# First stage of a Mamba + MoE layer on one core: SiLU three tiles behind its copy, statistics matmuls later, weight splits beside the first statistics

## The chip, the cores and the metric

The kernel runs on one core of a Trainium2 chip. The core has five engines that run side by side and meet at semaphores: TensorE (PE, with its weight loads shown as PEld), VectorE (DVE), ScalarE (ACT), GpSimd (POOL) and SyncE (SP), which here only issues DMAs. The metric is the device time of one execution in microseconds (us), from the first to the last instruction with what lies around them.

## The reference, cut to what matters

One metaformer layer on x of 2 x 512 x 64 x 64, that is two batches of 4096 tokens with 512 channels: a Mamba layer, then a mixture of experts. The part that is changed computes the first lines of the Mamba layer.

```python
x0 = _ln_c(x)                                   # norm over channels
xn = (xf - mu) * rsqrt(var + EPS) * ln_w + ln_b # norm again, with weights
xz = xn @ in_proj_w.T                           # 512 -> 2048
xin, z = jnp.split(xz, 2, axis=-1)              # 1024 each
xc = silu(conv4(xin) + conv_b)                  # 4 taps along time, per channel
x_dbl = xs @ x_proj_w.T                         # 1024 -> 64
...                                             # selective scan, out_proj, norm, experts
```

## The kernel before, in words

The program has four stages with a barrier between them. Stage A does what is shown above and stores u (the SiLU of the convolution), z and x_dbl in DRAM; stage B scans and projects back; C routes; D runs the experts. Only stage A is changed.

Stage A walks over 16 steps (STEPS) of 256 time positions, both batches together, so a tile is 128 channels x 512 columns. Step q projects the tokens of q, and beside that prepares the normalised input of step q+1 and finishes x_dbl of step q-1. Each engine has its order written out by hand in its own step_a; steps 0, 1, 14 and 15 are written out, the rest is a loop over pairs of steps. The buffers of even and odd steps are separate (index s).

On PE, step q has 16 projections (project, i = 0 to 15). Each is 12 matmuls of 128x512 (4 blocks k of 128 input channels, times 3: high part of the weights with the high and the low part of x, low part of the weights with the high part of x). The projections write four PSUM banks in turn, so projection i waits until ACT has read bank i-4. i = 0 to 7 give z, i = 8 to 15 give xin, of which tile c = i - 8. Between them stand three other things: mean(q+1) ahead of i = 3 (one matmul that sums x over channels, which POOL has added down to one tile first), xdbl(q-1) ahead of i = 5 (eight matmuls on the finished u), var(q+1) ahead of i = 6 (the same as mean for the squares).

DVE centres x when the mean is there (centre), turns the variance into rstd (scale_var, then scale, with a square root on ACT between them), rounds x to its high and low part (split_x), and then runs the eight convolutions of the step (convolve: one TENSOR_SCALAR and three SCALAR_TENSOR_TENSOR of 128x512 each), into two accumulators acc in turn.

ACT reads the z tiles out of PSUM with SiLU (copy_z) and the xin tiles with a copy (copy_xin), squares the centred x (square), takes the root (root), applies the weights of the norm (affine), copies x_dbl out (copy_xdbl) and takes the SiLU of each convolution (silu_u). Root and SiLU need different activation tables; a table load stands ahead of each.

POOL adds four x tiles into one (add_tiles, two instructions), once for x and once for the squares. SP issues the DMAs in program order, each behind its wait. The load of x for step q+2 (load_x) waits until all projections of step q are done.

Ahead of step 0 the same preparation runs for step 0, and DVE splits the projection weights into a high and a low part, one split per block k (split_w: a CAST and a TENSOR_TENSOR of 128x2048).

Of the kernel before, what the change touches and what calls it, by code (L numbers as in the profile page):

```python
# [76 lines left out]
def metaformer_layer(nc, x, x_tok, ln_w, ln_b, in_wT, conv_w, conv_b, xp_wT, dt_wT, dt_b, A_log, D_skip,  # L77
# [28 lines left out]
    with ExitStack() as ctx:  # L106
# [39 lines left out]
        xh, xh_r = zip(*(arena.take_both(KD * W2T, "p (k t) -> p k t", k=KD) for _ in range(2)))  # L146
        rstd = arena.take(W2T)
        xin = arena.take(CI * NB * (TC + HALO)).rearrange("p (c b t) -> p c b t", c=CI, b=NB)
        acc = [arena.take(W2T).rearrange("p (b t) -> p b t", b=NB) for _ in range(2)]
        ub = [arena.take(CI * W2T).rearrange("p (c b t) -> p c b t", c=CI, b=NB) for _ in range(2)]  # L150
        zb = [arena.take(CI * W2T).rearrange("p (c b t) -> p c b t", c=CI, b=NB) for _ in range(2)]
        xd = arena.take(W2T, XD)
# [3 lines left out]
        def tok(q, b):  # L156

            return bass.ds(q * TC + b * L, TC)
# [202 lines left out]
        def _(sp):  # L361
# [19 lines left out]
                    sp.dma_start(xdbl_d[:, tok(q, b)], xd[:, b * TC:(b + 1) * TC]).then_inc(sem("A_xdbl_stored"), 16)  # L381

            def step_a(q, s, first, last):
                if not first:
                    store_xdbl(q - 1)
                sp.wait_ge(sem("A_proj_read"), 16 * q + CI)
                for b in range(NB):
                    sp.dma_start(z_v[:, :, tok(q, b)], zb[s][:, :, b, :]).then_inc(sem(f"A_z_stored{s}"), 16)
                if not last:
                    load_x(q + 2, s)  # L390
                sp.wait_ge(sem("A_silu_done"), CI * (q + 1))
                for b in range(NB):
                    sp.dma_start(u_v[:, :, tok(q, b)], ub[s][:, :, b, :]).then_inc(sem(f"A_u_stored{s}"), 16)
# [391 lines left out]
        def _(act):  # L785
# [29 lines left out]

            def silu_u(q, s, c):
                act.wait_ge(sem("A_convolved"), CI * q + c + 1)
                act.activation(ub[s][:, c], acc[c % 2], ACT.Silu).then_inc(sem("A_silu_done"), 1)

            def copy_xdbl(q):  # L820
                act.wait_ge(sem("A_xdbl_done"), q + 1)
# [3 lines left out]
            def step_a(q, s, half, first, last):  # L825

                at_least(act, sem(f"A_z_stored{s}"), 32 * half)
                for i in range(CI):
                    copy_z(q, s, i)
                    if i == 2 and not last:  # L830
                        square(q + 1, 1 - s)
                    if i == 5 and not first:
                        copy_xdbl(q - 1)
                    if i == 6 and not last:
                        root(q + 1)
                if not last:
                    affine(q + 1, 1 - s)
                at_least(act, sem(f"A_u_stored{s}"), 32 * half)
                for c in range(CI):
                    copy_xin(q, c)  # L840
                    if c >= 1:
                        silu_u(q, s, c - 1)
                silu_u(q, s, CI - 1)

            square(0, 0)
            root(0)
# [5 lines left out]
                step_a(2 * j + 1, 1, j, False, False)  # L852
            step_a(STEPS - 2, 0, STEPS // 2 - 1, False, False)
            step_a(STEPS - 1, 1, STEPS // 2 - 1, False, True)
            copy_xdbl(STEPS - 1)
            barrier(act)

# [250 lines left out]
        def _(pe):  # L1108
# [16 lines left out]
            def project(q, s, i):  # L1125


                at_least(pe, sem("A_proj_read"), 16 * q + i - 3)
                m = (CI + i) % (2 * CI)
                o = proj_ps[i % 4][:, :]  # L1130
                for k in range(KD):
                    hi, lo = in_hi_r[:, k, m * P:(m + 1) * P], in_w_r[:, k, m * P:(m + 1) * P]
                    pe.matmul(o, hi, xh_r[s][:, k, :], start=(k == 0), stop=False)
                    pe.matmul(o, hi, xn_r[s][:, k, :], start=False, stop=False)
                    ins = pe.matmul(o, lo, xh_r[s][:, k, :], start=False, stop=(k == KD - 1))
                ins.then_inc(sem("A_projected"), 1)
# [9 lines left out]
            def step_a(q, s, half, first, last):  # L1146
                pe.wait_ge(sem("A_xn_ready"), q + 1)
                for i in range(16):
                    if i == 3 and not last:
                        mean(q + 1, 1 - s)  # L1150
                    if i == 5 and not first:
                        xdbl(q - 1, 1 - s)
                    if i == 6 and not last:
                        var(q + 1, 1 - s)
                    project(q, s, i)

            mean(0, 0)
            var(0, 0)
            pe.wait_ge(sem("A_w_split"), KD)
            step_a(0, 0, 0, True, False)  # L1160
            step_a(1, 1, 0, False, False)
            with pe.Fori(1, STEPS // 2 - 1) as j:
# [246 lines left out]
        def _(dve):  # L1409
# [38 lines left out]

            def convolve(q, c):
                dve.wait_ge(sem("A_proj_read"), 16 * q + CI + c + 1)  # L1450
                at_least(dve, sem("A_silu_done"), CI * q + c - 1)
                o = acc[c % 2]
                taps = NTAP - 1
                dve.tensor_scalar(o, xin[:, c, :, 0:TC], cw[:, c * NTAP:c * NTAP + 1], cb[:, c:c + 1], ALU.mult, ALU.add)\
                    .then_inc(sem("A_tap"), 1)
# [11 lines left out]
            def step_a(q, s, last):  # L1467
                if not last:
                    centre(q + 1, 1 - s)
                    scale_var(q + 1)  # L1470
                    scale(q + 1, 1 - s)
                    split_x(q + 1, 1 - s)
                for c in range(CI):
                    convolve(q, c)
                save_halo(q)

            centre(0, 0)
            scale_var(0)
            scale(0, 0)
            split_w(0)  # L1480
            split_x(0, 0)
            for k in range(1, KD):
                split_w(k)
            step_a(0, 0, False)
            step_a(1, 1, False)
            with dve.Fori(1, STEPS // 2 - 1) as j:
# [406 lines left out]
```

## Time and profile before

| | before |
|---|---|
| median of 3 runs | 6806.9 us (6801.87 to 6815.67) |
| the profiled execution, its own time | 6804.34 us |
| span of the profile, first to last instruction | 6802.6 us |
| PE / DVE / ACT / POOL busy | 78% / 72% / 56% / 54% of the span |
| stage A, first instruction of stage B | at 998.5 us |
| first projection in stage A | at 50.80 us |

The profiled execution lies 2.6 us under the median. Times in the rows are from the start of its span. A row of the timeline gives start, duration, engine, source line, operation, what it writes and reads; in square brackets how long the engine had been idle, and what ended that. Matmuls overlap, so a row's duration (0.40 us) is longer than the distance to the next one (0.23 us). "PEclk" is the granted clock of PE: 1.00 is 2.4 GHz and 0.50 is 1.2 GHz.

### The profile page before, as it was taken

What the parts mean: (1) busy time and instruction counts of PE and PEld (TensorE: products, weight loads), DVE (VectorE), ACT (ScalarE), POOL (GpSimd) and SP (SyncE); (2) the same over time, 40 slices, a digit from 0 to 9 for tenths busy, and PEclk for the clock granted to TensorE, in tenths of its full rate; (3) what the DMA queues carried; (4) which work ended last, traced back from release to release, by engine and by line L of the source; (5) the groups of instructions that cost most, each with busy time, mean ns of one, the idle gap of its engine ahead of it and who ended that gap; (6) DMA issues with size and microseconds to landing.
All of it is one profiled execution on the core that took longest, in us unless ns stands there. A gap on an engine that the chain in (4) does not pass through costs nothing.

```text
span 6802.6 us, 83032 instructions
## 1 busy us (share of the span) xinstructions
PE 5305.6 (78%) x27178; PEld 4300.8 (63%) x27178; DVE 4929.3 (72%) x3802; ACT 3782.3 (56%) x8026; POOL 3644.7 (54%) x1871
## 2 busy tenths in 40 slices
PE   6999985767676766676666666666289999999999
PEld 5666654555555555555555555554188888888888
DVE  5666659999999999999999999997833223322332
ACT  3333337777777777777777777775023323323332
POOL 1111108888888888888888888886201111111111
PEclk9999986777777777777777777777599999999999
DMA  2222233222222223222222222221102212221220
GB/s 89 95 89 95 89 90 82 69 68 68 70 70 67 70 65 72 67 73 61 75 63 75 65 75 65 73 66 36 51 19 75 66 26 75 74 64 32 74 71 7
DMA packets 385307, 454.72 MB, mean 67 GB/s; under 512 B 30387, under 2 KB 312115, under 8 KB 384530
## 3 DMA queue, kind: packets, MB, share of 16 engines
q1 hardware_dynamic: 364946, 414.84, 21.5%
q0 software_dynamic: 20096, 36.68, 2.9%
q8 instruction: 125, 2.05, 0.1%
q14 instruction: 140, 1.15, 0.1%
HBM read 332.12 MB, written 122.88 MB: 67 GB/s over the span
## 4 chain that ended last, share of the span: by engine, by line
PE 28%; POOL 24%; issue 23%; DVE 9%; POOLq 1%; ACT 0%; DVEq 0%; DMA 0%; SPq 0%; ACTq 0%
POOL buffer L594 11%; POOL buffer L609 5%; PE banks L1384 4%; PE banks L1366 4%; PE banks L1386 4%; PE banks L1385 4%; PE banks L1368 4%; PE banks L1367 4%; DVE buffer L1541 3%; DVE banks L1530 3%; POOL buffer L626 2%; POOL buffer L602 2%; POOL buffer L584 2%; POOL buffer L614 2%; PE banks L1349 0%
## 5 line engine op out<-in xcount | busy, mean ns | idle before, releaser
L594 POOL TENSOR_TENSOR buffer<-buffer 128x2048 f32<-128x2048 f32 x512 | 2135.7, 4172 | 428.3 <-ACT buffer L902 426.9
L1541 DVE TENSOR_TENSOR_SCAN buffer<-buffer,banks 128x2056 f32<-128x2056 f32 x512 | 2271.2, 4436 | 53.5 <-DVE banks L1530 11.5
L1202 PE MATMUL banks<-buffer 128*128 128x128 f32 x8192 | 1536.3, 366 | 626.4 <-POOL buffer L594 625.2
L1202 PEld LDWEIGHTS banks<-buffer 128*128 128x128 f32 x8192 | 1397.2, 195 | 784.9 <-POOL buffer L594 769.3
L910 ACT ACTIVATE buffer<-buffer 128x256 f32<-128x256 f32 x4096 | 1683.6, 494 | 0.0
L1530 DVE TENSOR_TENSOR banks<-banks,buffer 128x2048 f32<-128x2048 f32 x512 | 1175.0, 2295 | 0.0
L759 POOL DMA_INDIRECT out_dram<-buffer x80 | 130.4, 1630 | 1580.1 <-DVE buffer L1818 1209.1
L1078 ACT ACTIVATE buffer<-banks,buffer 128x256 f32<-128x256 f32 (+1 forms) x640 | 296.7, 466 | 1195.4 <-PE banks L1368 1195.4
L1366 PE MATMUL banks<-buffer 128*128 128x256 f32 (+1 forms) x2560 | 713.7, 279 | 1.5 <-DVE buffer L1777 1.5
L1368 PE MATMUL banks<-buffer 128*128 128x256 f32 (+1 forms) x2560 | 713.2, 279 | 0.0
L1367 PE MATMUL banks<-buffer 128*128 128x256 f32 (+1 forms) x2560 | 712.6, 278 | 0.0
L1794 DVE TENSOR_TENSOR buffer<-buffer 128x512 fp32r<-128x512 f32 (+1 forms) x320 | 215.2, 673 | 651.0 <-ACT buffer L1082 651.0
L902 ACT ACTIVATE buffer<-buffer 128x8 f32<-128x8 f32 x512 | 109.0, 213 | 866.6 <-DVE buffer L1541 845.4
L1214 PE MATMUL banks<-buffer 128*128 128x128 f32 x512 | 136.8, 360 | 553.9 <-ACT buffer L928 553.6
L1384 PE MATMUL banks<-buffer 128*128 128x512 f32 (+1 forms) x1280 | 508.4, 397 | 0.0
L1386 PE MATMUL banks<-buffer 128*128 128x512 f32 (+1 forms) x1280 | 505.1, 395 | 0.0
L1385 PE MATMUL banks<-buffer 128*128 128x512 f32 (+1 forms) x1280 | 505.0, 395 | 0.0
L1814 DVE TENSOR_TENSOR buffer<-banks,buffer 128x512 f32<-128x512 f32 x80 | 55.2, 690 | 610.7 <-PE banks L1386 610.7
L553 POOL TENSOR_TENSOR buffer<-buffer 128x1024 f32<-128x1024 f32 x32 | 78.1, 2440 | 763.6 <-DMA buffer<-in_x 291.7
L1366 PEld LDWEIGHTS banks<-buffer 128*128 128x128 f32 x2560 | 483.7, 189 | 4.1 <-DVE buffer L1777 1.9
L1367 PEld LDWEIGHTS banks<-buffer 128*128 128x128 f32 x2560 | 483.6, 189 | 1.7
L1368 PEld LDWEIGHTS banks<-buffer 128*128 128x128 f32 x2560 | 484.3, 189 | 0.0
(206 smaller groups left out, 9155.0 us busy)
## 6 DMA issues: line engine op xcount, KB each, us to landing
buffer<-xdbl_d SPq DMA_DIRECT2D x256, 384.0 KB, 7.1
buffer<-in_w SPq DMA_DIRECT2D x64, 1024.0 KB, 7.8
z_d<-buffer SPq DMA_DIRECT2D x32, 1024.0 KB, 6.0
u_d<-buffer SPq DMA_DIRECT2D x32, 1024.0 KB, 6.6
buffer<-u_d SPq DMA_DIRECT2D x256, 128.0 KB, 2.2
buffer<-xdbl_d SPq DMA_DIRECT2D x128, 256.0 KB, 4.9
buffer<-z_d SPq DMA_DIRECT2D x256, 128.0 KB, 2.1
buffer<-in_x SPq DMA_DIRECT2D x32, 512.0 KB, 4.7
```

The costliest lines, as they stand in the source:

```text
L594: pool.tensor_tensor(hv, hv, Crep[b][:, h * HN:(h + 1) * HN, :], ALU.mult)\
L609: pool.tensor_tensor(sp_l, sp_l, sp_q, ALU.mult).then_inc(sem("B_square_used"), 1)
L910: ins = act.activation(seg(dA[h])[:, n, 1:SEG], delta[b][:, c, :], ACT.Exp, scale=A_neg[:, c * NS + h * HN + n:c * NS + h * HN + n + 1])
L1202: ins = pe.matmul(yT_ps[:, a * P:(a + 1) * P], seg(hb[(2 * c + h) % 4])[:, k, 1 + a * P:1 + (a + 1) * P], ident, start=False, stop=(h == 1 ...
L1366: pe.matmul(o, hi, x_hi_r[xb][:, kk, 0:n], start=(kk == 0), stop=False)
L1367: pe.matmul(o, hi, x_lo_r[xb][:, kk, 0:n], start=False, stop=False)
L1368: ins = pe.matmul(o, lo, x_hi_r[xb][:, kk, 0:n], start=False, stop=(kk == KD - 1))
L1384: pe.matmul(ps, hi, w2_hi_r[:, h, :], start=(h == 0), stop=False)
L1385: pe.matmul(ps, hi, w2_lo_r[:, h, :], start=False, stop=False)
L1386: ins = pe.matmul(ps, lo, w2_hi_r[:, h, :], start=False, stop=(h == HM - 1))
L1530: dve.tensor_tensor(dbu[:, :, 1:SEG], du_ps.rearrange("p (o t) -> p o t", o=1).broadcast_to([P, HN, TC]), Brep[b][:, h * HN:(h + 1) * HN, ...
L1541: dve.tensor_tensor_scan(hb[(2 * c + h) % 4], dA[h], banks[:, 0:HN * SEG], 0.0, ALU.mult, ALU.add)\
```

## The change

- ACT takes the SiLU of tile c three copies later: in step q, after copy_xin(c) comes silu_u(c-3). The last three SiLUs of a step move into the next step, behind copy_z 1, 3 and 4. There are four accumulators in place of two, and DVE waits for the SiLU four tiles back.
- On PE, mean moves from i = 3 to 5, var from i = 6 to 8, xdbl from i = 5 to 11. On ACT, square, root, affine and copy_xdbl move with them: square behind copy_z 5, root behind copy_z 7, affine behind copy_xin 2, copy_xdbl behind copy_xin 6.
- DVE does the first convolution of a step ahead of split_x.
- SP stores z first and then x_dbl of the step before.
- Ahead of step 0, DVE runs the weight splits between the parts of the first statistics, and PE's first projection waits for one weight block after another in place of all four.

```diff
-        acc = [arena.take(W2T).rearrange("p (b t) -> p b t", b=NB) for _ in range(2)]
+        ACCS = 4
+        acc = [arena.take(W2T).rearrange("p (b t) -> p b t", b=NB) for _ in range(ACCS)]
+        SILU_LAG = 3
+        SILU_NEXT = {1: 5, 3: 6, 4: 7}
+        MEAN_AT, VAR_AT, XDBL_AT = 5, 8, 11
...
             def step_a(q, s, first, last):
-                if not first:
-                    store_xdbl(q - 1)
                 sp.wait_ge(sem("A_proj_read"), 16 * q + CI)
                 for b in range(NB):
                     sp.dma_start(z_v[:, :, tok(q, b)], zb[s][:, :, b, :]).then_inc(sem(f"A_z_stored{s}"), 16)
+                if not first:
+                    store_xdbl(q - 1)
                 if not last:
                     load_x(q + 2, s)
...
             def silu_u(q, s, c):
                 act.wait_ge(sem("A_convolved"), CI * q + c + 1)
-                act.activation(ub[s][:, c], acc[c % 2], ACT.Silu).then_inc(sem("A_silu_done"), 1)
+                act.activation(ub[s][:, c], acc[c % ACCS], ACT.Silu).then_inc(sem("A_silu_done"), 1)
...
                 for i in range(CI):
                     copy_z(q, s, i)
-                    if i == 2 and not last:
+                    if not first and i in SILU_NEXT:
+                        silu_u(q - 1, 1 - s, SILU_NEXT[i])
+                    if i == 5 and not last:
                         square(q + 1, 1 - s)
-                    if i == 5 and not first:
-                        copy_xdbl(q - 1)
-                    if i == 6 and not last:
-                        root(q + 1)
                 if not last:
-                    affine(q + 1, 1 - s)
+                    root(q + 1)
                 at_least(act, sem(f"A_u_stored{s}"), 32 * half)
                 for c in range(CI):
                     copy_xin(q, c)
-                    if c >= 1:
-                        silu_u(q, s, c - 1)
-                silu_u(q, s, CI - 1)
+                    if c >= SILU_LAG:
+                        silu_u(q, s, c - SILU_LAG)
+                    if c == 2 and not last:
+                        affine(q + 1, 1 - s)
+                    if c == 6 and not first:
+                        copy_xdbl(q - 1)
...
+            for c in range(CI - SILU_LAG, CI):
+                silu_u(STEPS - 1, 1, c)
             copy_xdbl(STEPS - 1)
...
                 for k in range(KD):
+                    if isinstance(q, int) and q == 0 and i == 0:
+                        pe.wait_ge(sem("A_w_split"), k + 1)
...
                 for i in range(16):
-                    if i == 3 and not last:
+                    if i == MEAN_AT and not last:
                         mean(q + 1, 1 - s)
-                    if i == 5 and not first:
+                    if i == XDBL_AT and not first:
                         xdbl(q - 1, 1 - s)
-                    if i == 6 and not last:
+                    if i == VAR_AT and not last:
                         var(q + 1, 1 - s)
                     project(q, s, i)
...
-            pe.wait_ge(sem("A_w_split"), KD)
...
-                at_least(dve, sem("A_silu_done"), CI * q + c - 1)
-                o = acc[c % 2]
+                at_least(dve, sem("A_silu_done"), CI * q + c + 1 - ACCS)
+                o = acc[c % ACCS]
...
+                convolve(q, 0)
+                if not last:
                     split_x(q + 1, 1 - s)
-                for c in range(CI):
+                for c in range(1, CI):
                     convolve(q, c)
                 save_halo(q)
 
+            split_w(0)
             centre(0, 0)
+            split_w(1)
             scale_var(0)
+            split_w(2)
             scale(0, 0)
-            split_w(0)
             split_x(0, 0)
-            for k in range(1, KD):
-                split_w(k)
+            split_w(3)
```

Two places show how the instructions stand. The first is ACT in the second half of step 1, from the normalisation weights on; L800 is affine, L813 copy_xin, L818 silu_u (before). buffer27 is xin, buffer28 and buffer29 are the accumulators, buffer31 is u.

```order
L800 ACTIVATE buffer18<-buffer18,buffer17,buffer16 128x512 x4
L813 ACTIVATE buffer27<-banks 128x2x256 x2
L818 ACTIVATE buffer31<-buffer28 128x512
L813 ACTIVATE buffer27<-banks 128x2x256
L818 ACTIVATE buffer31<-buffer29 128x512
L813 ACTIVATE buffer27<-banks 128x2x256
L818 ACTIVATE buffer31<-buffer28 128x512
L813 ACTIVATE buffer27<-banks 128x2x256
L818 ACTIVATE buffer31<-buffer29 128x512
```

The same place on ACT in the changed kernel; L799 is root, L804 affine, L817 copy_xin, L822 silu_u, L827 copy_xdbl; buffer28 to buffer31 are the accumulators, buffer33 is u.

```order
L799 ACTIVATE buffer26<-buffer26 128x512
L817 ACTIVATE buffer27<-banks 128x2x256 x3
L804 ACTIVATE buffer18<-buffer18,buffer17,buffer16 128x512 x4
L817 ACTIVATE buffer27<-banks 128x2x256
L822 ACT_TABLE_LOAD
L822 ACTIVATE buffer33<-buffer28 128x512
L817 ACTIVATE buffer27<-banks 128x2x256
L822 ACTIVATE buffer33<-buffer29 128x512
L817 ACTIVATE buffer27<-banks 128x2x256
L822 ACTIVATE buffer33<-buffer30 128x512
L817 ACTIVATE buffer27<-banks 128x2x256
L822 ACTIVATE buffer33<-buffer31 128x512
```

Before, each copy from the third on stood behind the SiLU of the tile two before it. Now four copies go ahead of the first SiLU, each SiLU is that of the tile three before, and root, affine and the table load for SiLU have moved to among the copies.

The second place is DVE ahead of step 0, before: L1419 centre, L1425 scale_var, L1430 and L1432 scale, L1437 and L1439 split_x, L1444 and L1446 split_w.

```order
L1419 TENSOR_TENSOR buffer<-buffer,banks 128x2048 [waits A_mean_done]
L1425 TENSOR_SCALAR buffer<-banks 128x512 [waits A_var_done]
L1430 RECIPROCAL buffer<-buffer 128x512 [waits A_rooted]
L1432 TENSOR_TENSOR buffer<-buffer 128x2048 [waits A_inverted]
L1444 CAST buffer<-buffer 128x2048 [waits A_in_w_loaded0]
L1446 TENSOR_TENSOR buffer<-buffer 128x2048 [waits A_w_rounded]
L1437 CAST buffer<-buffer 128x2048 [waits A_normalised]
L1439 TENSOR_TENSOR buffer<-buffer 128x2048 [waits A_x_rounded]
L1444 CAST buffer<-buffer 128x2048 [waits A_in_w_loaded1]
```

And DVE at that place in the changed kernel: L1427 centre, L1433 scale_var, L1438 and L1440 scale, L1445 and L1447 split_x, L1452 and L1454 split_w.

```order
L1452 CAST buffer<-buffer 128x2048 [waits A_in_w_loaded0]
L1454 TENSOR_TENSOR buffer<-buffer 128x2048 [waits A_w_rounded]
L1427 TENSOR_TENSOR buffer<-buffer,banks 128x2048 [waits A_mean_done]
L1452 CAST buffer<-buffer 128x2048 [waits A_in_w_loaded1]
L1454 TENSOR_TENSOR buffer<-buffer 128x2048 [waits A_w_rounded]
L1433 TENSOR_SCALAR buffer<-banks 128x512 [waits A_var_done]
L1452 CAST buffer<-buffer 128x2048 [waits A_in_w_loaded2]
L1454 TENSOR_TENSOR buffer<-buffer 128x2048 [waits A_w_rounded]
L1438 RECIPROCAL buffer<-buffer 128x512 [waits A_rooted]
L1440 TENSOR_TENSOR buffer<-buffer 128x2048 [waits A_inverted]
L1445 CAST buffer<-buffer 128x2048 [waits A_normalised]
L1447 TENSOR_TENSOR buffer<-buffer 128x2048 [waits A_x_rounded]
```

The split of block 0 now stands ahead of centre, those of blocks 1 and 2 around scale_var, and only that of block 3 is left behind split_x; nothing stands between scale and split_x any more.

## Rows read from the trace of the kernel before

**Rows 1.** Window, its length, busy PE PEld DVE ACT POOL, PEclk, DMA share, GB/s.

```profile
50.80:980.90 930.10, 875.27 (x3372) 628.11 (x3372) 570.10 (x612) 338.83 (x516) 111.13 (x58) 0.98 0.27 88
```

**Rows 2.** Waits of PE, 50 to 981 us: us in total, times, longest.

```profile
PE banks L1133 <- ACT buffer L806: 32.7, 15, 2.7
PE banks L1116 <- POOL buffer L556: 22.1, 14, 1.9
```

**Rows 3.** Timeline: ACT, POOL and DVE around 400 us.

```profile
409.49 0.63 ACT L818 ACTIVATE buffer<-buffer 128x512 f32<-128x512 f32 x1 [2.19 <-DVE buffer L1458]
...
400.34 2.77 POOL L553 TENSOR_TENSOR buffer<-buffer 128x1024 f32<-128x1024 f32 x1 [42.56 <-DMA buffer<-in_x]
...
400.78 2.62 DVE L1454 TENSOR_SCALAR buffer<-buffer 128x512 f32<-128x512 f32 x1
...
406.56 0.54 DVE L1454 TENSOR_SCALAR buffer<-buffer 128x512 f32<-128x512 f32 x1
```

**Rows 4.** Timeline of PE around 711 to 722 us, and a mean at 818 us.

```profile
710.74 0.40 PE L1135 MATMUL banks<-buffer 128*128 128x512 f32 x1
...
718.41 0.40 PE L1134 MATMUL banks<-buffer 128*128 128x512 f32 x1
...
720.75 0.40 PE L1135 MATMUL banks<-buffer 128*128 128x512 f32 x1
...
722.07 0.39 PE L1134 MATMUL banks<-buffer 128*128 128x512 f32 x1
...
818.15 1.12 PE L1116 MATMUL banks<-buffer 128*128 128x512 f32 x2 [1.38 <-POOL buffer L556]
```

**Rows 5.** Windows of equal length after the start and after two waits of PE.

```profile
50.80:55.20 4.40, 4.40 (x10) 3.46 (x11) 0.00 (x0) 0.00 (x0) 0.00 (x0) 1.00 0.00 0
...
818.15:821.55 3.40, 3.40 (x13) 2.47 (x14) 3.26 (x6) 0.64 (x1) 0.00 (x0) 1.00 0.00 0
877.90:881.30 3.40, 3.40 (x9) 2.68 (x8) 3.26 (x6) 0.63 (x1) 0.00 (x0) 0.50 0.00 0
```

**Rows 6.** Timeline, the statistics of step 1, from mean to the squares' sum.

```profile
61.34 1.02 PE L1116 MATMUL banks<-buffer 128*128 128x512 f32 x2
61.54 0.60 ACT L806 ACTIVATE buffer<-banks 128x512 f32<-128x512 f32 x1 [2.20 <-PE banks L1135]
...
62.40 2.29 DVE L1419 TENSOR_TENSOR buffer<-buffer,banks 128x2048 f32<-128x2048 f32 x1 [11.66 <-PE banks L1116]
...
64.72 1.91 ACT L791 ACTIVATE buffer<-buffer 128x2048 f32<-128x2048 f32 x1 [2.58 <-DVE buffer L1419]
...
69.19 1.30 POOL L556 TENSOR_TENSOR buffer<-buffer 128x512 f32<-128x512 f32 x1
```

**Rows 7.** Landing of the projection weights, and timeline ahead of step 0.

```profile
DMA to landing us min/median/max: 7.0/9.9/13.0
...
4.39 1.94 SPq L397 DMA_DIRECT2D buffer<-in_in_wT  x4
...
11.38 1.26 POOL L556 TENSOR_TENSOR buffer<-buffer 128x512 f32<-128x512 f32 x1
...
14.87 2.29 DVE L1419 TENSOR_TENSOR buffer<-buffer,banks 128x2048 f32<-128x2048 f32 x1 [10.13 <-PE banks L1116]
...
26.57 1.27 POOL L556 TENSOR_TENSOR buffer<-buffer 128x512 f32<-128x512 f32 x1
...
27.75 3.35 DVE L1430 RECIPROCAL buffer<-buffer 128x512 f32<-128x512 f32 x1 [0.69 <-ACT buffer L795]
...
33.47 2.93 ACT L800 ACTIVATE buffer<-buffer 128x512 f32<-128x512 f32 x4 [5.75 <-DVE buffer L1432]
...
36.81 1.22 DVE L1437 CAST buffer<-buffer 128x2048 fp32r<-128x2048 f32 x1
...
40.27 1.22 DVE L1444 CAST buffer<-buffer 128x2048 fp32r<-128x2048 f32 x1
...
50.80 0.79 PE L1133 MATMUL banks<-buffer 128*128 128x512 f32 x1 [24.47 <-DVE buffer L1446]
```

## The prediction

> **What bounds the kernel now.** I read the stages first, then the waits of the engine that is busy in the stage of the change, then the timeline around those waits. In stage A, from the first projection to the last, PE is busy for 875 of 930.1 us [rows 1]; DVE is busy for 570 and ACT for 339, so neither can be the limit by its work. PE is, and its order is fixed, so stage A is as long as PE's work plus PE's stops. Two stops recur once a step [rows 2]: ahead of mean PE waits for POOL's sum of x (22.1 us in 14 steps, at most 1.9 each), and at a projection it waits for ACT to empty a bank (32.7 us in 15). What is late behind each: x is loaded only when the projections of the step before are done; POOL idles for 42.56 us until it lands and starts at 400.34 [rows 3], and the sum is too late for i = 3. And ACT does not empty the bank since a SiLU stands ahead of the copy and waits for its convolution, the last of them for 2.19 us [rows 3].
>
> How much PE could do without stops follows from its pieces [rows 4]. From 718.41 to 720.75 ten matmuls start, 0.234 us each, so a projection of 12 takes 2.80. A var (720.75 to 722.07 is 1.32 less two matmuls) takes 0.85, and a mean I set equal. An xdbl (710.74 to 718.41, less two) takes 7.20. Stage A has 256 projections, 30 statistics and 15 xdbl between first and last: 716.8 + 25.5 + 108.0 = 850.3 us. The other 80 of the 930.1 are 54.8 of waits, and 25 of restarts and of matmuls at the lower clock: in 3.40 us PE does 13 matmuls where the granted clock is 1.00 (2.4 GHz), and 9 where it is 0.50 (1.2 GHz) [rows 5]. The first ten after the start take 4.4 us in place of 2.3, whatever the order, so 852.4 is the floor.
>
> **Statistics later (mean 3 to 5, var 6 to 8).** POOL's sum keeps its place in time, and PE asks for it two projections (5.6 us) later, against waits of at most 1.9 [rows 2]. This wait goes, with 3.7 us to spare. Var is what is late next. From the start of mean, t: DVE's centre starts at t + 1.06 and ends at t + 3.35 [rows 6]. But square now stands behind copy_z 5, whose projection ends at t + 0.85 + 2.80; a copy starts 0.20 after its projection (61.34 to 61.54) and takes 0.60, so square starts at t + 4.4 and ends at t + 6.3. From there to the end of POOL's sum it was 66.63 to 70.49, 3.9 us: t + 10.2. PE has done three projections by t + 0.85 + 8.4 = t + 9.25. So PE waits 0.9 us once a step, 15 times: 14 us. Its bounds are 0 (square behind centre and not behind the copy would end at t + 5.3, sum at t + 9.2) and 1.9, the longest wait of this kind now [rows 2].
>
> **SiLU later, four accumulators.** I followed a step from T = 0 (its first projection) with var's wait of 0.9 in it; it is 54.6 long. Copies of xin end at 28.6, 31.4, 34.2, then xdbl runs on PE, and 44.2, 47.0, 49.8, 52.6, 55.4. On DVE, centre ends at 17.4 and scale_var at 25.9; root, reciprocal (3.35) and product (2.29) end at 32.3 [rows 6, 7]. Convolution 0 takes 2.9 (406.56 to its SiLU at 409.49 [rows 3]) and ends at 35.2. Affine (2.93) stands behind copy 2 and ends at 37.1; split_x takes 3.46 [rows 7] and ends at 40.6, fourteen us ahead of the step that needs it. Seven convolutions follow back to back and end at 60.9, which is 6.3 in the next step; centre there wants DVE at 15.1. A SiLU three behind its copy finds its convolution done: SiLU 0 stands behind copy 3 at 44.2, convolution 0 ended at 35.2; SiLU 7 is at 14.8 of the next step, convolution 7 at 6.3. So ACT holds no bank past its turn, and the 32.7 us go. xdbl at i = 11 wants SiLU 7 at 33.4; it has been there for 18 us. DVE's slack of 9 us also covers one collision with POOL's sum of x, which held a DVE instruction for 2 us [rows 3]; were that cover gone, a late centre would lengthen var's wait one for one.
>
> The moved stores cost nothing on the path: z goes out earlier, x_dbl is read by stage B alone, and u, now issued behind SiLU 7 in the next step, is away a whole step before its buffer is written again. The load of x stands behind the store of x_dbl on SP, see the rivals. The two new accumulators move addresses of stage A alone, and I price that at nothing. The number of table loads a step is two as before.
>
> **Lower clock.** With waits of 0.9 us I take it that none of the dips is left: after the wait of 1.38 us that ended at 818.15 [rows 4] the clock stayed at 1.00, and soon after one of the longest kind, ahead of mean at 877, it was 0.50 [rows 5]. Both are ends of PE's stops ahead of mean; 0.9 lies beyond the shorter. A dip costs 0.9 to 1.3 (four matmuls of 13 are late, at 0.234 to 0.33 each), which is the bound: nothing, or that in each step.
>
> **The start.** Four splits of 3.46 (a pair of these forms: 36.81 to 40.27) stand now on DVE ahead of the first projection: one between scale and split_x, three (10.5 us) behind it [rows 7]. The one between hid affine, which was done at 36.40 where split_x began at 36.81, so that gives 0.4. The three behind give 10.5: the split of block 3 needs 3.46 after split_x, and PE's first nine matmuls take 4.0 at their slow pace before they want it. Against that, the split of block 2 stands between scale_var (its end is 27.06) and the reciprocal, which started at 27.75: plus 2.8. Block 0 has landed at 4.39 + 7.0 = 11.4, and its split would end at 14.9, where centre starts today: plus 0. That is a start at 50.8 - 10.5 - 0.4 + 2.8 = 42.7. But POOL adds x at 11.38 to 12.64, and x of step 1 until 27.84, just where two of the splits begin. A TENSOR_SCALAR of DVE that takes 0.54 alone took 2.62, from 400.78 to 403.40, ending 0.3 after POOL's instruction of 400.34 to 403.11 [rows 3]; DVE stood still for POOL. I take it for the CAST of the splits as well: block 0 begins at 12.7, plus 1.3; POOL's second sum then ends at 29.1, where the split of block 2 would begin at 28.4, plus 0.7, and 0.5 for the middle split against the squares' sum. So the start is 45.2, 5.6 earlier; 42.7 is the other bound.
>
> The Trainium skill, "SBUF — State Buffer", section "SBUF: two separate sides", says that DVE and GpSimd share one pair of ports under an exclusive lock: the one that starts first holds it for its whole instruction, and the other blocks fully. It speaks against splits laid beside POOL's sums. Going by this rule the start is 45.2; without it 42.7. The trace agrees, with 2.62 for 0.54.
>
> **The sum.** First projection at 45.2; floor 852.4; var 14: the last projection ends at 911.6, in place of 980.9. That is 69 us (5.6 at the start; 79.8 of stops and slow matmuls less 2.1 that stay at the start and 14 that are new). Behind the last projection stand the same copy, convolution, SiLU, xdbl, store and barrier, and the stages after are not touched. The profiled execution took 6804.3, so 6735; the median of the runs lies 2.6 higher. I say **6737**.
>
> **Rivals.**
> 1. *Var does not wait, or the start is free of collisions*: for it, that both waits are sums of small parts. 14 less, and 2.5 less: 6720. Chance 0.10.
> 2. *The clock dips stay*, since each step still has a stop, which grows: 15 x (1.0 + 1.3) = 34 at most, 6770; half of it 6753. For it: a mean clock of 0.98 now [rows 1]; against it the short wait without a dip. Chance 0.13.
> 3. *The gain is lost to an equal new stop* (within 0.2%, which is 13.6 us and about what a measurement of this kernel can tell from no change): 55 of the 69 back, 3.7 us a step. A copy waiting for var on ACT could do it: root stands ahead of copy_xin 0 and waits until 26.1, and that bank is wanted by i = 12 at 43.4: 15 us of slack, and an equal loss on DVE behind it. 6795. Chance 0.04.
> 4. *Slower*: the load of x, which now stands behind the store of x_dbl on SP. That waits for copy_xdbl, which stands behind SiLU 3 and so behind convolution 3. By the times above copy_xdbl ends at 53.8, two issues of 0.5 each [rows 7] end at 54.8, and the load's own condition is met at 54.8: equal. Each us that SiLU 3 is later delays POOL's sum. The first 3.7 are free, then PE waits for mean. To end slower by 13.6, 83 us must come from 14 steps, 5.9 each, so SiLU 3 would have to be 9.6 us late, and convolution 3, done at 49.3 for a SiLU at 52.6, 13 late. From there it decides: 6820. DVE has no such delay in the trace, where POOL's sum held an instruction for 2 us. Chance 0.03.
>
> **How the numbers follow.** The forecast (6728 to 6746) has 0.70. The range reaches to rival 1 and over half of rival 2: **6719 to 6766**, which leaves out 0.1 or a little more. Faster by over 0.2%: 0.93; within: 0.04; slower: 0.03.
>
> **What the profile after would show.** First projection at 45 and a last one ending near 912; z stores 54.6 us apart; no wait of PE for ACT in the loop, none for POOL ahead of mean, one of 0.9 ahead of var; the SiLU group of ACT with hardly any wait for DVE; granted clock 1.00 throughout. It is wrong if PE waits at mean (x late), if a wait for ACT stays in the loop, if dips go on, or if stage B shows a time of its own that differs by more than some us.

## The result, and the profile after

The changed kernel takes 6733.65 us (median of 4 runs, 6732.72 to 6734.21), the kernel before 6806.14 (4 runs, 6801.87 to 6815.67): a ratio of 0.9889, 95% interval 0.9874 to 0.9905. The forecast was 6737, with a range of 6719 to 6766. Faster was right, and the size is 3 us off.

Three views answer to [rows 1], [rows 2] and the clock of [rows 5]: the windows over stage A of the changed kernel, from the first projection to the last; PE's waits in it (us in total, times, longest); and one of sixteen equal windows of that stretch in the changed kernel, then one in the kernel before (columns as in [rows 1]; the granted clock is the third from the end).

```profile
44.38:912.21 867.83, 856.98 (x3372) 619.46 (x3372) 535.41 (x614) 343.35 (x514) 107.50 (x58) 1.00 0.29 94
```

```profile
PE banks L1129 <- POOL buffer L560: 10.8, 15, 0.8
```

```profile
478.30:532.53 54.23, 53.51 (x212) 38.40 (x211) 33.63 (x39) 21.68 (x33) 7.38 (x4) 1.00 0.30 98
...
457.72:515.85 58.13, 54.01 (x201) 38.03 (x200) 34.14 (x35) 20.69 (x31) 7.64 (x4) 0.94 0.24 76
```

PE's busy time fell from 875.27 to 856.98, though it does the same matmuls: what went is time at the lower clock and at restarts behind waits, of which there are 15 in place of 29. Its two recurring waits, 54.8 us together [rows 2], are gone, and a new one of 10.8 stands ahead of var (L1129). The mean granted clock is 1.00 in place of 0.98. It is 1.00 in each of the sixteen windows; in the kernel before nine of sixteen lie at 0.94 or 0.97, for nine stretches of 3.4 to 6.8 us at 0.50.

The start moved from 50.80 [rows 7] to 44.38, the last projection's end from 980.8 to 912.21: 68.6 us. At the first matmul of stage B the difference is 70.1, and the profiled spans differ by 71.1 (6802.6 and 6731.5), so 2.5 us come behind the last projection, about 1 of them behind the start of stage B. Nearly the whole effect lies in stage A.

### The profile page after: what moved, and what is told of

Same layout as the page of the kernel before. It is cut to its first block, busy times and chain, and to the rows that moved or that the text cites. A ratio compares the mean times of both kernels' runs of the same rounds, so it can differ in the third digit from the quotient of the medians.

```text
span 6731.5 us, 83024 instructions
## 1 busy us (share of the span) xinstructions
PE 5280.1 (78%) x27178; PEld 4287.8 (64%) x27178; DVE 4892.8 (73%) x3802; ACT 3787.8 (56%) x8026; POOL 3641.7 (54%) x1871
## 4 chain that ended last, share of the span: by engine, by line
PE 28%; POOL 24%; issue 23%; DVE 9%; POOLq 1%; ACT 0%; DVEq 0%; DMA 0%; SPq 0%; ACTq 0%
POOL buffer L598 11%; POOL buffer L613 5%; PE banks L1392 4%; PE banks L1393 4%; PE banks L1394 4%; PE banks L1374 4%; PE banks L1376 4%; PE banks L1375 4%; DVE buffer L1552 3%; DVE banks L1541 3%; POOL buffer L630 2%; POOL buffer L606 2%; POOL buffer L588 2%; POOL buffer L618 2%; PE banks L1357 1%
## 5 line engine op out<-in xcount | busy, mean ns | idle before, releaser
L1552 DVE TENSOR_TENSOR_SCAN buffer<-buffer,banks 128x2056 f32<-128x2056 f32 x512 | 2271.1, 4436 | 52.4 <-DVE banks L1541 10.8
L1210 PEld LDWEIGHTS banks<-buffer 128*128 128x128 f32 x8192 | 1397.5, 195 | 789.3 <-POOL buffer L598 773.9
L1825 DVE TENSOR_TENSOR buffer<-banks,buffer 128x512 f32<-128x512 f32 x80 | 55.2, 690 | 610.8 <-PE banks L1394 610.8
L1222 PEld LDWEIGHTS banks<-buffer 128*128 128x128 f32 x512 | 65.2, 171 | 661.2 <-issue 646.6
L1374 PEld LDWEIGHTS banks<-buffer 128*128 128x128 f32 x2560 | 483.7, 189 | 4.0 <-DVE buffer L1788 1.9
L1375 PEld LDWEIGHTS banks<-buffer 128*128 128x128 f32 x2560 | 483.5, 189 | 1.7
L1376 PEld LDWEIGHTS banks<-buffer 128*128 128x128 f32 x2560 | 484.3, 189 | 0.0
```

The lines of the kernel that those rows point to most:

```text
L1210: ins = pe.matmul(yT_ps[:, a * P:(a + 1) * P], seg(hb[(2 * c + h) % 4])[:, k, 1 + a * P:1 + (a + 1) * P], ident, start=False, stop=(h == 1 ...
L1374: pe.matmul(o, hi, x_hi_r[xb][:, kk, 0:n], start=(kk == 0), stop=False)
L1375: pe.matmul(o, hi, x_lo_r[xb][:, kk, 0:n], start=False, stop=False)
L1376: ins = pe.matmul(o, lo, x_hi_r[xb][:, kk, 0:n], start=False, stop=(kk == KD - 1))
L1552: dve.tensor_tensor_scan(hb[(2 * c + h) % 4], dA[h], banks[:, 0:HN * SEG], 0.0, ALU.mult, ALU.add)\
```

## One step, followed in the trace after

The timeline of the changed kernel around 383 to 438 us: DVE's centre, ACT's copy_z 5 and square, POOL's sum of squares; then SiLU 3, copy_xdbl, the store of x_dbl, the load of x and POOL's sum of x; the next centre.

```profile
383.02 2.29 DVE L1427 TENSOR_TENSOR buffer<-buffer,banks 128x2048 f32<-128x2048 f32 x1 [9.08 <-PE banks L1123]
...
385.82 0.60 ACT L810 ACTIVATE buffer<-banks 128x512 f32<-128x512 f32 x1 [2.54 <-PE banks L1144]
386.31 1.91 ACT L795 ACTIVATE buffer<-buffer 128x2048 f32<-128x2048 f32 x1
...
390.77 1.27 POOL L560 TENSOR_TENSOR buffer<-buffer 128x512 f32<-128x512 f32 x1
...
420.55 0.62 ACT L822 ACTIVATE buffer<-buffer 128x512 f32<-128x512 f32 x1
421.07 0.58 ACT L827 ACTIVATE buffer<-banks 64x512 f32<-64x512 f32 x1
...
421.82 1.18 SPq L385 DMA_DIRECT2D xdbl_d<-buffer  x2
423.30 1.00 SPq L379 DMA_DIRECT2D buffer<-in_x  x2
...
431.38 1.30 POOL L560 TENSOR_TENSOR buffer<-buffer 128x512 f32<-128x512 f32 x1
...
437.71 2.29 DVE L1427 TENSOR_TENSOR buffer<-buffer,banks 128x2048 f32<-128x2048 f32 x1 [9.08 <-PE banks L1123]
```

Centre ends at 385.31, and square starts at 386.31, right behind the copy and not behind centre: ACT had waited 2.54 for PE to finish the projection that copy_z 5 empties. From the next centre's 437.71, less the 1.06 of [rows 6], mean is asked for at 436.65; POOL's sum of x ended at 432.68. From centre to centre the step is 54.69 long.

The SiLU at 420.55 starts with no idle time ahead of it: its convolution is long done, where SiLUs before waited [rows 3]. And DVE itself is free for 9.08 us before each centre.

## The experiments

Each time is that of a single run with a profile, except for the last two kernels, which were timed in several runs.

**The start.** e1 has the old order of the splits, and PE waits for all four ahead of the first projection:

```diff
-            split_w(0)
             centre(0, 0)
-            split_w(1)
             scale_var(0)
-            split_w(2)
             scale(0, 0)
+            split_w(0)
             split_x(0, 0)
-            split_w(3)
+            for k in range(1, KD):
+                split_w(k)
```

> The changed kernel with the start of before: three splits of the weights behind split_x again, and PE waits for all four. Theory (PE's order is the bound from the first projection on, so a start moves the whole stage): the first projection starts at 50.8 in place of 44.4, the last ends 6.4 later, near 918.6, and the time is 6739 to 6740. Rival (the first steps are paced by x loads, which don't move, so part of a late start is caught up): the last projection ends at 912 to 916, 6733 to 6737.

6740.5. PE's timeline of e1 shows the first projection:

```profile
50.73 0.80 PE L1140 MATMUL banks<-buffer 128*128 128x512 f32 x1 [24.47 <-DVE buffer L1453]
```

The first projection starts 6.35 later than in the changed kernel, the last ends at 917.88, 5.7 later, and stage B starts 7.0 later. Of a later start at most 0.7 is caught up.

**Statistics in their old places.** e2: `MEAN_AT, VAR_AT, XDBL_AT = 3, 6, 11`, square behind copy_z 2, root behind copy_z 6.

> The changed kernel with mean, var, square and root in their old places (mean at 3, var at 6, square behind copy_z 2, root behind copy_z 6); SiLU, xdbl and start stay changed. Theory (mean comes too early for POOL's sum of x): PE waits for POOL ahead of mean again, 1.4 to 2.2 in each of 14 steps, 20 to 30 in all; the wait of 10.8 ahead of var goes, since the chain runs from a mean that is itself late, or shrinks; some clock dips of about 1 us each come back. The time is 6742 to 6765. Rival (with SiLU later the statistics would have fitted in their old places): no wait ahead of mean over 0.5, 6720 to 6733.

6747.7. PE's waits in stage A of e2:

```profile
PE banks L1123 <- POOL buffer L560: 19.6, 14, 1.9
PE banks L1129 <- POOL buffer L560: 4.1, 1, 4.1
```

The wait ahead of mean is back, at nearly the size of [rows 2] and just under the 20 expected, and the last projection ends 14.1 later: 23.7 of waits in place of 10.8 makes 12.9 of it. Only one clock dip came, beside the wait of 4.1. No wait for ACT is in the list: with mean at 3, the 32.7 of [rows 2] can go without the wait ahead of mean growing.

**What holds square.** e6 puts it behind copy_z 4, e4 leaves it and asks for var a projection later, e5 asks for mean a projection earlier:

```diff
-                    if i == 5 and not last:     # square, changed kernel
+                    if i == 4 and not last:     # e6
-        MEAN_AT, VAR_AT, XDBL_AT = 5, 8, 11
+        MEAN_AT, VAR_AT, XDBL_AT = 5, 9, 11     # e4
+        MEAN_AT, VAR_AT, XDBL_AT = 4, 8, 11     # e5
```

> The changed kernel with square behind copy_z 4 in place of 5. Theory (PE's wait ahead of var is there because square stands behind copy_z 5, while centre is done before): square starts when centre is done, about 1 us earlier, POOL's sum ends 1 us earlier, the wait ahead of var falls from 10.8 in all to under 2; 6722 to 6725. Rival (POOL's sum is held by DVE's instructions beside it, or centre is what is late): the wait stays at 7 to 11, 6730 to 6733. Second rival (the copies behind the waiting square make banks late): a wait of PE for ACT appears, 6733 or more.

> The changed kernel with var at 9 in place of 8. Theory (PE asks 0.7 too early, and one projection is 2.8): the wait of 10.8 ahead of var goes and nothing takes its place, since DVE is done with convolutions 9 us ahead of the next centre: 6721 to 6724. Rival (reciprocal, product, affine and convolution 0 come 2.1 later, and a SiLU or copy behind them holds a bank): waits of PE for ACT of 0.5 to 1 a step, 6730 to 6740.

> The changed kernel with mean at 4 in place of 5; square stays behind copy_z 5 and var at 8. Theory (square is held by copy_z 5, not by centre): though centre is 2.8 earlier, the wait ahead of var stays at 10 to 11.5 in all; no wait ahead of mean appears, since POOL's sum of x was there about 3.7 ahead of mean, and 2.8 are taken: 6732 to 6735. Rival (the chain that runs from mean sets var): the wait ahead of var goes, 6721 to 6724.

e6: 6720.6; e4: 6718.4; e5: 6733.6. In e6 the square starts behind centre, as ACT's timeline shows by what it waited for:

```profile
380.58 1.91 ACT L795 ACTIVATE buffer<-buffer 128x2048 f32<-128x2048 f32 x1 [2.06 <-DVE buffer L1427]
```

PE's wait ahead of var then falls to 0.8 in all, in one step. In e5 centre starts at 379.92, 3.1 earlier than in the changed kernel, but square at 386.01, 0.3 earlier, and the wait stays:

```profile
PE banks L1129 <- POOL buffer L560: 10.8, 15, 0.8
```

So it was copy_z 5 and not centre that set var, and mean can be asked for 2.8 earlier without a wait. In e4 PE has no wait from the first projection to the last, and that stretch takes 853.3 (44.37 to 897.63), against the forecast's floor of 852.4. e4 and e6 lie 1 to 3 under the times expected, which counted the wait of 10.8 and not the restarts behind it.

**SiLU's lag and xdbl's place.** Four kernels. e3b undoes the lag; e10 is e3b with xdbl at 6, e7 the changed kernel with xdbl at 6; e11 is the kernel before with xdbl at 11, copy_xdbl behind copy 6 and the store of x_dbl behind that of z.

```diff
-        ACCS = 4
-        SILU_LAG = 3
-        SILU_NEXT = {1: 5, 3: 6, 4: 7}
+        ACCS = 2
+        SILU_LAG = 1
+        SILU_NEXT = {}
...
                 for c in range(CI):
                     copy_xin(q, c)
-                    if c >= SILU_LAG:
-                        silu_u(q, s, c - SILU_LAG)
                     if c == 2 and not last:
                         affine(q + 1, 1 - s)
+                    if c >= SILU_LAG:
+                        silu_u(q, s, c - SILU_LAG)
                     if c == 6 and not first:
                         copy_xdbl(q - 1)
+                silu_u(q, s, CI - 1)
...
-            for c in range(CI - SILU_LAG, CI):
-                silu_u(STEPS - 1, 1, c)
```

> The changed kernel with SiLU one tile behind its copy, two accumulators, and the last SiLU inside its step; affine stands ahead of the SiLU of its turn. Statistics, xdbl and start stay changed. Theory (a SiLU ahead of a copy makes the bank late): PE waits for ACT at projections again, 2 to 2.5 a step, 25 to 40 in all, with dips of about 1 us in some steps: 6760 to 6785. Since split_x now stands between convolutions 0 and 1, the waits may be longer than the 32.7 of before. Rival (the waits of before came from affine's old place ahead of the copies, not from the lag): waits for ACT under 5 in all, 6733 to 6740.

> e3b with xdbl at i = 6 in place of 11. In e3b PE waited for ACT only in step 0 and at the start of step 1 (6.0 us), the one step that has no xdbl among its xin tiles; in the other 15 steps the pause of 7.2 us lay between copies 2 and 3. Theory (it is xdbl's place that took the 32.7 of waits away, since DVE's convolutions catch up behind copy 2 while PE does xdbl): with the pause ahead of the xin tiles, PE waits for ACT in most steps, 2 to 6 each, 30 to 90 in all; the wait ahead of var goes, since 7.2 of work stands in front of it; 6760 to 6830. Rival (xdbl's place is worth nothing, affine's place behind copy 2 and convolution 0 ahead of split_x do it): waits for ACT under 8 in all, and without the wait ahead of var 6738 to 6745.

> The changed kernel with xdbl at i = 6 in place of 11; SiLU lag of 3, four accumulators, SiLU 5 to 7 in the next step. Theory (the lag alone, without xdbl's pause, is enough to keep the banks free: 7.2 us later var makes DVE's convolutions end at about 13.6 of the next step, where centre wants DVE at 15): PE waits for ACT under 1 a step, some at xdbl for SiLU 7; the wait of 10.8 ahead of var goes; 6721 to 6733. Rival (the lag needs the pause: SiLUs wait for convolutions, copies are late, and centre is late too): 2 or more of waits a step, 6750 to 6800.

> The kernel before with xdbl at i = 11 in place of 5, and what that needs: copy_xdbl behind copy 6 of xin, the store of x_dbl behind that of z. SiLU lag of 1, two accumulators, affine ahead of the copies, statistics and start are those of before. Theory (xdbl's place alone takes PE's waits for ACT away): they fall from 32.7 to under 8; PE's wait for POOL ahead of mean stays at 20 to 30; 6765 to 6780. Rival (affine ahead of the copies, or the lag, makes the banks late): 20 or more of waits for ACT stay, 6790 to 6805.

The times, and PE's waits within stage A, in us:

| | xdbl at 6 | xdbl at 11 |
|---|---|---|
| lag 1, two accumulators | e10: 6842.5 (ACT 53.0, mean 28.4, var 0.7) | e3b: 6751.1 (ACT 6.0, mean 2.1, var 10.8) |
| lag 3, four accumulators | e7: 6721.3 (ACT 0, mean 0.4, var 0.7) | changed: 6733.2 (ACT 0, mean 0, var 10.8) |

e3b fell between its two expectations. PE's waits of e3b from 125 us on, so without steps 0 and 1, name ACT nowhere:

```profile
PE banks L1128 <- POOL buffer L560: 10.1, 14, 0.7
PE banks L1122 <- POOL buffer L560: 2.1, 8, 0.4
```

Its 6.0 of waits for ACT are two, in step 0 and the start of step 1, and step 0 is the one that has no xdbl between copies 2 and 3 of xin. e10 takes that pause away from all the steps, and PE waits for ACT 15 times at each of two places; the time is 12 above the upper bound given:

```profile
PE banks L1141 <- ACT buffer L817: 33.2, 15, 2.2
PE banks L1122 <- POOL buffer L560: 28.4, 13, 2.5
PE banks L1141 <- ACT buffer L810: 19.8, 15, 4.0
```

e7 has neither the pause nor the short lag and doesn't wait for ACT. So, from step 2 on, either is enough to free the banks: the lag, or 7.2 us of xdbl behind copy 2, in which DVE's convolutions catch up. What was switched as the lag is three things, the lag itself, four accumulators, and the last SiLUs in the next step; they were not parted. e7 is even 12 faster than the changed kernel, since xdbl ahead of var covers the 0.72. SiLU 7 did not hold xdbl at 6. But e7 spends the margin at mean: its load of x leaves 4.0 to 4.3 after the last projection of a step, the sum of x mostly ends 0.1 to 0.2 ahead of mean, and once mean waits 0.4.

e11 has few waits for ACT, as its theory expected, and a time in the range of its rival. PE's waits in its stage A:

```profile
PE banks L1116 <- POOL buffer L556: 40.5, 14, 3.2
PE banks L1133 <- ACT buffer L806: 2.7, 1, 2.7
```

The waits for ACT fell from 32.7 to 2.7, as the theory said, and those ahead of mean rose from 22.1 to 40.5. The last projection ends 4.8 earlier. The time is 6798.7, against 6806.1 of the kernel before beside it, but single runs of the kernel before lie between 6800 and 6816, so that the waits say more here than the time.

The rise ahead of mean is not the time won at the banks; it was brought in by the move of the stores. The last projection's last matmul and the load of x behind it, in the kernel before:

```profile
393.89 0.40 PE L1135 MATMUL banks<-buffer 128*128 128x512 f32 x1
...
394.47 1.01 SPq L375 DMA_DIRECT2D buffer<-in_x  x2
```

The same in e11, with the store of x_dbl that now stands ahead of the load:

```profile
394.49 0.40 PE L1135 MATMUL banks<-buffer 128*128 128x512 f32 x1
...
395.41 1.14 SPq L381 DMA_DIRECT2D xdbl_d<-buffer  x2
396.81 1.04 SPq L375 DMA_DIRECT2D buffer<-in_x  x2
```

The load leaves 0.2 after the end of that matmul in the kernel before and 1.9 in e11; in e11's 13 long waits ahead of mean it is 1.8 to 2.2, in the kernel before 0.1 to 0.2. POOL's sum is about 0.4 shorter in e11, where no convolution runs beside it, and the wait is about 1.4 longer in each of the 13 steps: that is the 18.4. This is the mechanism of the prediction's rival 4. e2 shows the two waits without it: there the load leaves 0.1 to 0.5 after the last projection, no wait for ACT is left, and 19.6 stand ahead of mean.

It is worth seeing where in a step the kernel before waited for ACT. All 15 waits lie ahead of the fifth projection of a step: its bank is read by copy_z 0, which stands behind SiLU 7 of the step before, which waits for convolution 7. Around 410 us, behind the SiLU of 409.49 [rows 3]:

```profile
410.03 1.55 ACT L806 ACTIVATE buffer<-banks 128x512 f32<-128x512 f32 x3
...
410.66 0.50 PE L1133 MATMUL banks<-buffer 128*128 128x512 f32 x1 [2.17 <-ACT buffer L806]
```

In 14 of the 15, POOL's sum of x had held DVE's convolutions for 2.9 to 3.0 in all (2.08 of it in the row at 400.78 [rows 3]), which is more than the longest wait of 2.7; the last wait, in the step without a mean, came without. So POOL's sum may be what made convolution 7 too late. No run parts it from the lag; e10 shows that the lag of 1 can make PE wait without it, since there the sum starts behind the convolutions.

e10's waits ahead of mean, though mean is at 5, are those of rival 4. The timeline of e10: the last projection of a step, SP's queue, POOL's sum of x:

```profile
407.99 0.50 PE L1141 MATMUL banks<-buffer 128*128 128x512 f32 x1 [2.23 <-ACT buffer L817]
...
419.24 1.14 SPq L385 DMA_DIRECT2D xdbl_d<-buffer  x2
420.65 1.04 SPq L379 DMA_DIRECT2D buffer<-in_x  x2
...
428.61 1.26 POOL L560 TENSOR_TENSOR buffer<-buffer 128x512 f32<-128x512 f32 x1
```

That projection ends at 412.4, which is all that the load of x waits for by itself. It goes out at 420.65, 8 us later, behind the store of x_dbl, whose copy on ACT stands behind SiLUs that wait for DVE.

**The split of block 2.** In the changed kernel it stands between scale_var and the reciprocal. e12 puts it ahead of scale_var, where DVE idled for 5.75; e13 between scale and split_x, where it idled for 2.99. Both have var at 9.

```diff
             split_w(1)
+            split_w(2)     # e12
             scale_var(0)
-            split_w(2)     # changed kernel
             scale(0, 0)
+            split_w(2)     # e13
             split_x(0, 0)
             split_w(3)
```

> The changed kernel with var at 9 (as e4) and the split of block 2 ahead of scale_var, where DVE idled for 5.75 us in the changed kernel's start, in place of behind it. Theory (the split stood on the path to the first projection, between scale_var and the reciprocal, for 4.2: a CAST of 1.95 beside POOL's sum of x and an addition of 2.29; ahead of scale_var it meets POOL's sum of squares and costs up to 1.3 there): the first projection starts at 40.2 to 42.3 in place of 44.4, the last ends at 893.5 to 895.6, and the time is 6714 to 6716.5. Rival (the CAST beside the sum of squares holds POOL in turn, so that var is later by as much as is won): start at 43.4 to 44.4, 6717.5 to 6718.5.

> The changed kernel with var at 9 and the split of block 2 between scale and split_x, where DVE idled for 2.99 us while ACT did affine and POOL had nothing to do. In e12 the same split, laid beside POOL's sum of squares, won 0.3 us of 4.2, since POOL's two sums took 3.43 and 3.19 in place of 2.34 and 1.26. Theory (the loss was the lock between POOL and DVE and not the split itself): the reciprocal starts at 28.7 in place of 32.1, the split costs 0.5 over the affine that hides it, the first projection starts at 41.3 to 41.8, and the time is 2.6 to 3.1 under e4's 6718.4: 6715 to 6716 in a profiled run of e4's kind. Rival (the splits are on the path wherever they stand, or POOL's second sum of x, which runs until 28.8, now holds the reciprocal): start at 43 or later, 6717 or more.

e12: 6716.89 (median of 4, 6716.18 to 6717.93; 0.9866 of before, 0.9849 to 0.9882). The rival came true: the first projection starts at 44.08, 0.3 earlier. DVE and POOL in the timeline of e12:

```profile
21.56 1.22 DVE L1452 CAST buffer<-buffer 128x2048 fp32r<-128x2048 f32 x1
22.81 4.31 DVE L1454 TENSOR_TENSOR buffer<-buffer 128x2048 fp32r<-128x2048 f32 x1
...
21.54 3.43 POOL L557 TENSOR_TENSOR buffer<-buffer 128x1024 f32<-128x1024 f32 x1 [8.97 <-ACT buffer L795]
25.05 3.19 POOL L560 TENSOR_TENSOR buffer<-buffer 128x512 f32<-128x512 f32 x1
```

e13: 6715.20 (median of 4, 6714.77 to 6715.33; 0.9860 of before, 0.9844 to 0.9876). DVE and POOL in its timeline, and PE's first projection:

```profile
34.52 1.22 DVE L1452 CAST buffer<-buffer 128x2048 fp32r<-128x2048 f32 x1
35.77 2.29 DVE L1454 TENSOR_TENSOR buffer<-buffer 128x2048 fp32r<-128x2048 f32 x1
37.98 1.22 DVE L1445 CAST buffer<-buffer 128x2048 fp32r<-128x2048 f32 x1
...
21.69 2.34 POOL L557 TENSOR_TENSOR buffer<-buffer 128x1024 f32<-128x1024 f32 x1 [8.97 <-ACT buffer L795]
24.11 1.26 POOL L560 TENSOR_TENSOR buffer<-buffer 128x512 f32<-128x512 f32 x1
...
41.58 0.80 PE L1142 MATMUL banks<-buffer 128*128 128x512 f32 x1 [14.08 <-DVE buffer L1447]
```

The same split costs its 3.46 here, nearly all beside ACT's affine, and POOL's sums take 2.34 and 1.26. The start is 2.8 earlier than in the changed kernel, as expected. From the first projection to the last e13 takes 852.4 (41.58 to 894.02), the forecast's floor to 0.1. It is the fastest version here, 18 us under the changed kernel.

## Why the prediction was right, step by step

**PE is the bound of stage A, with a floor of 852.4.** Shown: e4 and e13 have no wait in that stretch and take 853.3 and 852.4; e1 shows that a later start moves nearly the whole stage.

**Mean later.** Right. The sum of x was due 3.7 us ahead of mean and was there 4.0 ahead; e2 brings 19.6 of waits back, and e5 shows that 2.8 of the margin were not needed.

**Var is late next.** Right in mechanism and size. With t the start of mean (383.02 less 1.06), square ran from t + 4.35 to 6.26 (forecast 4.4 to 6.3), and the sum ended at t + 10.08 (10.2). The wait is 0.72 where 0.9 was forecast, but the forecast left out the restart: stage A took 867.83, 15.4 over the floor, of which 10.8 are waits and 4.6 are left for 15 restarts, 0.3 each (against e4's 853.3 it is 3.7, 0.25 each). 14 was the term, 15.4 its value. e5 and e6 show that copy_z 5 held square.

**SiLU later.** The 32.7 went, and the timeline holds within 0.6: convolutions ended 60.3 into the step (forecast 60.9; step start 368.1, from the first xin copy's end at 396.73 less 28.6), copy_xdbl at 53.5 (53.8). What the text did not see is that the lag was not needed for it: with xdbl at 11 the lag of 1 has no waits after step 1 (e3b). It saw xdbl's move only as harmless to SiLU 7. So the cause that it gives is enough (e7), but not the only one that was there. The lag still pays for steps 0 and 1 and at mean: e3b is 18 us slower than the changed kernel, of which 14.6 lie between the first projection and the last. 6.0 are waits for ACT and 2.1 waits ahead of mean; two dips of the clock and the restarts of ten more stops must be in the other 6.5, which were not taken apart.

**Gains added up.** The sum counted the two old waits as if each could be won by itself, and that holds: in e2 the 32.7 is gone while 19.6 stay ahead of mean. e11 is no counterexample, since its 18.4 more ahead of mean come from the later load of x. What the sum left open is what DVE's hold by POOL's sum had to do with the 32.7. That the time came within 3 us is in part luck: the last projection ended 0.6 later than forecast (0.8 won at the start, 1.4 more at var), 2.5 came back behind it, where nothing was forecast, and the median lies 0.5 over the profiled execution, where 2.6 was added.

**Lower clock.** None of the dips (a granted clock of 0.50, 1.2 GHz) is left between the first projection and the last, as taken. e11 had 14 stretches in place of nine, one beside each of its 13 waits of 2.7 to 3.2 ahead of mean, e2 none beside 13 waits of 1.2 to 1.5, and before had them beside some of its waits of 1.9 to 2.7.

**The start.** 44.38 against 45.2. The collision of the split of block 2 is the size given: its CAST took 1.95 where 1.22 is usual, 0.7. The one of the middle split (0.5) didn't happen, and the CAST of block 0 ended at 13.57, as if begun at 12.35 and not at 12.7. Together that is the 0.8. The timeline of DVE in the changed kernel:

```profile
11.26 2.31 DVE L1452 CAST buffer<-buffer 128x2048 fp32r<-128x2048 f32 x1 [6.49 <-DMA buffer<-in_in_wT]
...
18.01 1.22 DVE L1452 CAST buffer<-buffer 128x2048 fp32r<-128x2048 f32 x1
...
27.91 1.95 DVE L1452 CAST buffer<-buffer 128x2048 fp32r<-128x2048 f32 x1
```

**The rivals.** Rival 1 (no wait ahead of var) is not what this kernel does, but e4, e6 and e7 are just that, at 6718 to 6721 where 6720 was worked out. Rival 4's mechanism is real: in the changed kernel the load goes out at 55.2 of the step (forecast 54.8), with 4.0 to spare; in e10 it comes 8 us after its own condition, and PE waits 28.4; e11 and e7 have it too, at 1.9 and about 4. Rival 3's 6795 is 3 more than its own terms give (6737 and 55 are 6792), which changes nothing.

## What to carry over

When an edit is tested alone, look at what had to move with it, before its result is read as that of the edit: in e11 one wait grew by 18.4 while another shrank by 30.0, and it looks as if time only changed its place; but a store had come to stand ahead of a load in an in-order queue, and the load's own start against its own condition shows it. A wait in front of the bound engine can be removed by making its supplier earlier, by asking later, or by putting other work of the bound engine in front; here e6, e4 and e7 did the three, each worth 12 to 15 us, with one number changed. And when work is moved into an engine's idle time, look at what its neighbours do in that stretch: the same 3.5 us split was worth 0.3 beside POOL and 2.8 beside ACT.

## What was not expected of the hardware

POOL and DVE hold each other in both directions. [rows 3] showed DVE held by POOL; in e12 POOL's two sums of squares took 3.43 and 3.19 where they take 2.34 and 1.26 alone, and a DVE addition between them took 4.31 in place of 2.29. The extra times fit the other's instructions: 1.09 beside a CAST of 1.22; 2.02 for the addition, beside a sum that ended at 24.97, 2.16 after the addition began; 1.93 for the second sum, beside the addition that ended at 27.12, 2.07 after the sum began. Together they cost PE's var 3.1 us (28.30 in place of 25.19).

This agrees with the Trainium skill, "SBUF — State Buffer", section "SBUF: two separate sides": a DVE instruction with two inputs in SBUF also takes the pair of ports, and the loser blocks for the winner's whole instruction. By the same section of the Trainium skill the one that starts first wins. Here the recorded starts don't bear that out: in e12's rows POOL's first sum starts 0.02 ahead of the CAST and is the one that is longer.
